# Expert results scattered to their tokens' rows as each tile ends, and token-stage steps moved into their own pair

## What was changed

Each result tile is sent by an indirect DMA from its buffer to rows of `expert_results` ordered by choice and token, and not stored by slots. The row number of every slot is worked out on the chip: the table `expert_marks` starts with numbers of spare rows, GpSimd scatters each token's row number (4 bytes) to its slot after it has scattered the token rows, and one plain load brings the table back to SBUF. After the last tile the results come back in eight plain DMAs, two or more to a chunk. Six small VectorE operations make the places in `expert_marks`. In the token stage the copies, the projection and the key and query steps of a pair are moved from the next pair of the loop to chunks 5 to 8 of the pair in which it is turned. The diff is cut to its core.

```diff
+            "spare_row": (TOPK * TPAD + np.arange(MT * P, dtype=np.int32)).reshape(P, MT),
+            "row_number": (np.arange(TOPK)[None, :, None] * TPAD + np.arange(TT)[None, None, :] * P
+                           + n[:, None, None]).astype(np.int32),
...
-    FINISH_AT, TURN_AT, COPY_AT, PROJECT_AT, K_AT, Q_AT, CLS_TURN_AT = 2, 3, 0, 1, 4, 7, 4
+    FINISH_AT, TURN_AT, COPY_AT, PROJECT_AT, K_AT, Q_AT, CLS_TURN_AT = 2, 3, 5, 6, 7, 8, 3
...
                 turn(pair, q)
-            if q >= 1 and chunk == PROJECT_AT:
-                project(pair - 1, q - 1)
+            if chunk == PROJECT_AT:
+                project(pair, q)
             if chunk == 0:
...
             step(n, n, n // CHUNKS)
-        project(PAIRS - 1, PAIRS - 1)
         turn(PAIRS, PAIRS)
...
-            if q >= 1 and chunk == COPY_AT:
-                batch_copies(pair - 1, q - 1)
-            if q >= 1 and chunk == Q_AT:
-                batch_q(pair - 1, q - 1)
+            if chunk == COPY_AT:
+                batch_copies(pair, q)
+            if chunk == Q_AT:
+                batch_q(pair, q)

         act.wait_ge(index_in, 32)
         by_pairs(act, step)
-        batch_copies(PAIRS - 1, PAIRS - 1)
-        batch_q(PAIRS - 1, PAIRS - 1)
...
             for h in range(2):
-                if q >= 1 and chunk == K_AT + h:
-                    batch_k(pair - 1, h)
+                if chunk == K_AT + h:
+                    batch_k(pair, h)

         by_pairs(dve, step)
         finish(PAIRS - 1, PAIRS - 1)
-        for b in (PAIRS - 1, PAIRS):
-            for h in range(2):
-                batch_k(b, h)
+        for h in range(2):
+            batch_k(PAIRS, h)
...
-    y_stored = [S(f"y_stored{i}") for i in range(4)]
-    gathered = [S(f"gathered{t}") for t in range(TT)]
+    mark = sb("mark", [P, TOPK, TT], I32)
+    mark_now = sb("mark_now", [P, MT], I32)
+    y_sent = [S(f"y_sent{i}") for i in range(4)]
+    marked, mark_set, mark_in, placed = S("marked"), S("mark_set"), S("mark_in"), S("placed")
+    back_in = [S(f"back_in{c}") for c in range(NC)]
...
+        sp.dma_start(mark[:, :, :], W["row_number"]).then_inc(mark_set, 16)
...

-        def store(i, j):
-            sp.wait_ge(y_done, i + 1)
-            sp.dma_start(ys[bass.ds(i * P, P), :], y[:, j, :]).then_inc(y_stored[j], 16)
-
-        by_tiles(sp, [(0, load), (3, store)])
+        for i in range(8):
+            load(i, i % 4)
+        sp.wait_ge(marked, 16 * TOPK * TT)
+        sp.dma_start(mark_now[:, :], marks.rearrange("(p i) c -> p (i c)", p=P)).then_inc(mark_in, 16)
+        for i in range(8, MT):
+            load(i, i % 4)
+        for j in range(4):
+            sp.wait_ge(y_sent[j], 16 * (MT // 4))
+        for c in range(NC):
+            full = min((c + 1) * 3, SHARE_T)
+            for k in range(TOPK):
+                at = k * TPAD
+                sp.dma_start(back[:, c * 3:full, k, :],
+                             results[at + c * TC:at + full * P, :].rearrange("(t p) e -> p t e", p=P)).then_inc(back_in[c], 16)
+                if c == NC - 1:
+                    sp.dma_start(back[0:TAIL, SHARE_T, k, :], results[at + SHARE_T * P:at + TOKENS, :]).then_inc(back_in[c], 16)
         flat = out.rearrange("b s e -> (b s) e")
...

-        for j in range(4):
-            pool.wait_ge(y_stored[j], 16 * (MT // 4))
-        pool.wait_ge(rows_set, 1)
+        pool.wait_ge(W["marks_clear"], 16)
+        pool.wait_ge(mark_set, 16)
+        pool.wait_ge(placed, 6)
         for t in range(TT):
             for k in range(TOPK):
                 n = tile_rows(t)
-                pool.indirect_dma_start(out=back[0:n, t, k, :], out_offset=None, in_=ys,
-                                        in_offset=bass.IndirectOffsetOnAxis(ap=slot[0:n, k, t, None], axis=0)
-                                        ).then_inc(gathered[t], 16)
+                pool.indirect_dma_start(out=marks, out_offset=bass.IndirectOffsetOnAxis(ap=mark_at[0:n, k, t, None], axis=0),
+                                        in_=mark[0:n, k, t, None], in_offset=None).then_inc(marked, 16)
+        pool.wait_ge(mark_in, 16)
+        for i in range(MT):
+            pool.wait_ge(y_done, i + 1)
+            pool.indirect_dma_start(out=results, out_offset=bass.IndirectOffsetOnAxis(
+                ap=mark_now[:, i, None], axis=0), in_=y[:, i % 4, :], in_offset=None).then_inc(y_sent[i % 4], 16)
         for c in range(NC):
...
+
+        dve.tensor_scalar(in_tiles[:, :, :], slot_f[:, :, :], 1.0 / P, None, ALU.mult).then_inc(placed, 1)
+        dve.tensor_scalar(mark_f[:, :, :], slot_f[:, :, :], float(MT), float(MT * P - 1), ALU.mult, ALU.add).then_inc(placed, 1)
+        dve.wait_ge(placed, 2)
+        dve.tensor_tensor(reached[:, :, :, :], W["iota"][:, None, None, :].to_broadcast([P, TOPK, TT, MT]),
+                          in_tiles[:, :, :, None].to_broadcast([P, TOPK, TT, MT]), ALU.is_le).then_inc(placed, 1)
+        dve.wait_ge(placed, 3)
+        dve.tensor_reduce(in_tiles[:, :, :], reached[:, :, :, :], AX_X, ALU.add).then_inc(placed, 1)
+        dve.wait_ge(placed, 4)
+        dve.scalar_tensor_tensor(out=mark_f[:, :, :], in0=in_tiles[:, :, :], scalar=-float(MT * P - 1), in1=mark_f[:, :, :],
+                                 op0=ALU.mult, op1=ALU.add).then_inc(placed, 1)
+        dve.wait_ge(placed, 5)
+        dve.tensor_copy(mark_at[:, :, :], mark_f[:, :, :]).then_inc(placed, 1)
...
             dve.wait_ge(y_mm, i + 1)
-            at_least(dve, y_stored[j], i // 4 * 16)
+            at_least(dve, y_sent[j], i // 4 * 16)
             dve.tensor_copy(y[:, j, :], psum[:, 6 + j % 2, 0:DIM]).then_inc(y_done, 1)
...
         for c in range(NC + 1):
             if c < NC:
+                dve.wait_ge(back_in[c], 16 * TOPK * (2 if c == NC - 1 else 1))
                 for t in range(c * 3, c * 3 + 3):
-                    dve.wait_ge(gathered[t], 16 * TOPK)
                     for k in range(TOPK):
                         dve.scalar_tensor_tensor(out=x_all[:, t, :], in0=back[:, t, k, :], scalar=share[:, t, k:k + 1],
...
-    ys = dram("expert_outputs", MT * P, DIM)
+    marks = nc.dram_tensor("expert_marks", (MT * P, 1), I32, kind="Internal").ap()
+    results = dram("expert_results", TOPK * TPAD + MT * P, DIM)
...
+            sp.dma_start(marks.rearrange("(p i) c -> p (i c)", p=P), a["spare_row"]).then_inc(marks_clear, 16)
             att1[0](sp)
             moe_p[0](sp)
```

More of the change, by code:

```diff
@@ L1144, in attention, with experts @@
     return program_sync, program_pool, program_tensor, program_scalar, program_vector, done
-def experts(nc, ctx, sem, W, x_all, xs, ys, out, attention_done):
+def experts(nc, ctx, sem, W, x_all, xs, marks, results, out, attention_done):
     sb = lambda n, shape, dt=F32: ctx.enter_context(nc.sbuf_tensor(f"moe_{n}", shape, dt))
@@ L1181, in experts @@
     slot = sb("slot", [P, TOPK, TT], I32)
+    in_tiles, mark_f = [sb(n, [P, TOPK, TT]) for n in ("in_tiles", "mark_f")]
+    reached = sb("reached", [P, TOPK, TT, MT])
+    mark_at = sb("mark_at", [P, TOPK, TT], I32)
     past = sb("past", [1, MT, EXPERTS])
@@ L1475, in experts @@
     return program_sync, program_pool, program_tensor, program_scalar, program_vector
-INPUTS = ["dft", "rank_row", "swaps", "ring_pos", "cls_pos", "causal", "spread", "own_v", "identity", "own", "before", "all_ones", "iota",
+INPUTS = ["dft", "rank_row", "swaps", "ring_pos", "cls_pos", "causal", "spread", "own_v", "identity", "own", "before", "all_ones", "iota", "row_number", "spare_row",
           "multiples", "not_past", "x", "cls", "w_tok", "b_tok",
@@ L1509, in build @@
         sb = lambda n, shape, dt=F32: ctx.enter_context(nc.sbuf_tensor(n, shape, dt))
-        fills_set, pads_set, loaded, xs_set, w1_in = (
+        fills_set, pads_set, loaded, xs_set, w1_in, marks_clear = (
             sem("fills_set"), sem("pads_set"), sem("loaded"), sem("xs_set"),
-            sem("w1_in"))
+            sem("w1_in"), sem("marks_clear"))
         loads = []
@@ L1569, in build @@
             w.update(shared)
-        moe.update(w2=a["w2"], w2_buf=w2_buf, back=back, xs_set=xs_set)
+        moe.update(w2=a["w2"], w2_buf=w2_buf, back=back, xs_set=xs_set, marks_clear=marks_clear, row_number=a["row_number"])
         with ExitStack() as second:
@@ L1580, in build @@
         att1 = attention(sem, "a1", layers[1], bufs, 1, raw, x_all, att0[-1])
-        moe_p = experts(nc, ctx, sem, moe, x_all, xs, ys, out, att1[-1])
+        moe_p = experts(nc, ctx, sem, moe, x_all, xs, marks, results, out, att1[-1])
         block = ctx.enter_context(nc.Block())
```

## What the kernel has to compute

```python
f = fftshift(fft2(images)); power = abs(crop(f, 192, 192))           # 64 x 3 images of 224 x 224
tokens = sort_by_radius(power).reshape(64, 16, 3 * 2304) @ W.T + b    # 16 rings
x = concat([cls, tokens], 1) + positions
x = layernorm(x + causal_attention(x))
h = layernorm(x, ln1); x = x + attention(h) @ proj_w.T + proj_b
t = layernorm(x, ln2).reshape(-1, 192)                                # 1088 x 192
top_val, top_idx = top_k(t @ gate_w.T + gate_b, 2); score = softmax(top_val)
for e in range(8):
    ye = gelu(t @ w1[e].T + b1[e]) @ w2[e].T + b2[e]                  # 192 -> 768 -> 192
    out = out + cw[:, e:e+1] * ye                                     # cw: score of e, 0 where not chosen
result = layernorm(x + out)
```

## Baseline

| | before |
|---|---|
| time, median of 3 (lowest to highest) | 905.45 us (904.2 to 921.55) |
| the profiled execution's own time | 905.87 us |
| its span | 904.0 us |
| TensorE matmul busy | 727.8 us (81%) |
| VectorE busy | 543.3 us (60%) |
| ScalarE busy | 429.9 us (48%) |
| GpSimd busy | 424.9 us (47%) |
| gathers of the token stage (L487), 144 | 144.2 us busy on GpSimd |
| last gathers (L1263), 18 | 17.0 us busy on GpSimd, idle 126.5 us before them |

### One profiled run, no edit

The page is one execution under the profiler, slowest core; times in us unless marked ns, Lnnn a source line. Parts: engine busy times, 40 slices in busy tenths (PEclk is TensorE's granted clock), DMA queues, the critical chain, the costliest instruction groups (busy, mean ns, idle before and its releaser), DMA issues.

```text
span 904.0 us, 16616 instructions
## 1 busy us (share of the span) xinstructions
PE 727.8 (81%) x5697; PEld 624.5 (69%) x5698; DVE 543.3 (60%) x1003; ACT 429.9 (48%) x821; POOL 424.9 (47%) x363
## 2 busy tenths in 40 slices
PE   5999999999999403988899997996998637999920
PEld 4888888888888303977888886764576626999920
DVE  3899999999999313445555554686797421222224
ACT  1777777777777603444444442232242104555500
POOL 4577777777777307777777750003002170000044
PEclk9999999999999856899999996597999557999975
DMA  9854458845788176555555546000005621111112
GB/s 227 215 141 117 133 147 223 234 143 142 194 236 302 38 211 202 143 152 144 152 153 149 155 126 177 1 2 1 1 2 212 191 89 39 52 52 51 45 55 69
DMA packets 81353, 115.66 MB, mean 128 GB/s; under 512 B 10999, under 2 KB 61148, under 8 KB 80924
## 3 DMA queue, kind: packets, MB, share of 16 engines
q1 hardware_dynamic: 69918, 81.84, 32.0%
q0 software_dynamic: 11392, 33.24, 13.0%
HBM read 91.75 MB, written 23.30 MB: 127 GB/s over the span
## 4 chain that ended last, share of the span: by engine, by line
PE 44%; POOL 20%; DVE 18%; issue 9%; DMA 5%; ACT 2%; DVEq 0%; SPq 0%; POOLq 0%; ACTq 0%
POOL rows L487 15%; PE ps L288 10%; PE psum L1328 6%; DVE folded L360 4%; PE psum L1315 4%; DVE fold L367 4%; PE ps L300 4%; PE ps L297 4%; PE psum L893 3%; DVE uv L377 3%; DMA power_table<-power 2%; PE psum L1318 2%; POOL power L1263 2%; POOL expert_inputs L1254 2%; PE psum L914 2%
## 5 line engine op out<-in xcount | busy, mean ns | idle before, releaser
L546 PE MATMUL psum<-power,tT 128*128 128x192 f32 x864 | 159.5, 338 | 68.1 <-DVE tT L659 67.9
L546 PEld LDWEIGHTS psum<-power,tT 128*128 128x128 f32 x864 | 143.5, 195 | 81.3 <-issue 47.3
L288 PE MATMUL ps<-dft,fold 112*112 112x97 f32 x1536 | 169.6, 264 | 19.2 <-POOL fold L255 11.2
L288 PEld LDWEIGHTS ps<-dft,fold 112*112 112x112 f32 x1536 | 163.8, 179 | 27.8 <-DVE folded L360 14.7
L487 POOL DMA_INDIRECT rows<-power_table,rank_row x144 | 144.2, 1001 | 70.7 <-issue 43.0
L262 POOL TENSOR_TENSOR ss<-uv 97x388 f32<-97x388 f32 x96 | 118.6, 1256 | 77.9 <-ACT uv L328 77.9
L596 ACT ACTIVATE scaled<-rows,swaps 128x384 f32<-128x384 f32 x144 | 80.7, 607 | 126.9 <-DMA rows<-power_table,rank_row 119.4
L659 DVE SCALAR_TENSOR_TENSOR tT<-rows,swaps,scaled 128x384 f32<-128x384 f32 x144 | 82.7, 617 | 82.9 <-ACT scaled L596 82.5
L360 DVE TENSOR_TENSOR folded<-ps,far 112x388 f32<-112x388 f32 x192 | 98.6, 554 | 17.5 <-ACT far L316 17.4
L255 POOL TENSOR_TENSOR fold<-img 112x896 f32<-112x896 f32 x48 | 102.8, 2142 | 12.3 <-DMA img<-in_x 7.4
L377 DVE TENSOR_TENSOR uv<-ps,odd 97x388 f32<-97x388 f32 x192 | 98.6, 555 | 14.0 <-ACT odd L321 12.4
(11 more groups left out here) (156 smaller groups left out, 912.6 us busy)
## 6 DMA issues: line engine op xcount, KB each, us to landing
img<-in_x SPq DMA_DIRECT2D x48, 784.0 KB, 5.2
power_table<-power SPq DMA_DIRECT2D x16, 576.0 KB
power<-in_w_tok SPq DMA_DIRECT2D x3, 1728.0 KB, 10.3
power_table<-power SPq DMA_DIRECT2D x1, 4656.0 KB
power<-in_w SPq DMA_DIRECT2D x8, 579.0 KB, 7.6
power<-in_w SPq DMA_DIRECT2D x4, 1152.0 KB, 10.8
rows<-power_table,rank_row POOLq DMA_INDIRECT x144, 3.1
expert_inputs<-zeros SPq DMA_DIRECT2D x1, 2304.0 KB, 9.5
```

The lines of the kernel that those rows point to most:

```text
L288: last = pe.matmul(ps1[0:HALF, j % 2, i, col:col + FREQ], fold[:, j // UPG % FOLD_RING, part, x0:x0 + HALF], dft[:, part * FREQ:(part + 1) ...
L546: last = pe.matmul(ps[:, q % 2, 0:DIM], points[:, j % SWAPPED, c, s].rearrange("p h b -> p (h b)"), wt[:, c, s, chunk, :], start=(chunk == ...
```

## A guess before measuring

The prediction took POOL's gathers to pace the token stage and hold up the kernel's end, with TensorE bounding the tile loop. Savings of about 3 us and 11 us, together 14 of 905.45, gave 891 us, range 884 to 900.

## On the chip

Change in run time: -1.5%.

| | before | after |
|---|---|---|
| time, median (lowest to highest) | 907.3 us (904.2 to 921.55), 4 runs | 892.88 us (890.52 to 909.42), 4 runs |
| ratio to before | | 0.9846, 95% interval 0.9805 to 0.9888 |
| profiled execution, its span | 905.87 us, 904.0 us | 893.64 us, 891.8 us |
| GpSimd busy | 424.9 us | 452.7 us |

The kernel is 1.5% faster, some 14 us by the ratio. A second comparison on another chip gave 893.53 us beside 907.64 us, ratio 0.9845 (0.9802 to 0.9888).

What follows compares the result with a forecast made beforehand.

Steps and rivals of the forecast that it cites:

- the end of the kernel: From the last store to the span's end: 18 gathers replaced by one scatter and plain reloads, span ending near 893, 11 us less.
- the end of the token stage: After the last ring matmul: pair 7's projection (1.77 us) and key multiplications (2.88 us) move inside the stage, saving about 3 us.
- one scatter and a reload: At the kernel's end: scatter 0.91 us on POOL, 2.3 to land, reload 3, waits 0.6; first chunk there at about 872.5.
- VectorE's sums: At the kernel's end, no longer hidden under gathers: three chunks of 3.9 us each and one normalisation of 1 us, ending at 885.2.
- the rest: At the kernel's end, the stretch from 896.52 to the span's end at 904.0, claimed to stay as it was.
- The roots behind the gathers: At the kernel's end: POOL's inverse roots wait behind the 18 gathers, which hold POOL until 890.37; no separate size given.
- The marks: Expert stage: 18 mark scatters add 16 us and their waits to POOL; four result buffers cover that, tile loop stays TensorE-bound.
- the way in which the time would have gone up: Mark scatters taking twice as long as row scatters, TensorE waiting some 15 us, moved steps stalling it: about 909 us; slower 0.05.

## Looking back

### Why the prediction was right

The change made the kernel 1.5% faster (907.3 to 892.88 us, ratio 0.9846, interval 0.9805 to 0.9888). The main cause is the end of the kernel: from the last result copy to the end of the span 38.8 us became 28.9 us, because 18 indirect gathers, issued one after the other by GpSimd over 22 us, gave way to one scatter and plain reloads, which had the first chunk there 6.9 us after the start of that copy. The smaller part is the end of the token stage, 19.5 us that became 14.8. The prediction named both and forecast 891 us. That the number came so near is in part luck: GpSimd's longer drain (2.0 us), which it did not count, was offset by an earlier high clock of TensorE in two places (1.7 and 1.4 us), which it did not count either.

- **The end of the kernel, forecast 11 us less, measured 9.9.** The forecast replaced the gathers by one scatter and a reload and let VectorE's sums stand open behind them. These steps came as forecast: the first chunk was there 6.5 us after the end of the last result copy (6.9 forecast), and VectorE's sums stood in the open for 12.5 us without a pause (12.7 forecast). What was mis-sized is the rest, which was to stay at 7.5 us and took 9.5: GpSimd's closing drain ends last in both kernels, and it grew from 6.89 to 8.85 us with 24 more indirect DMAs. With the roots taken off GpSimd, so that its drain runs early, the changed kernel's tail fell to 25.3 us.
- **The roots behind the gathers** were named as part of the delay: GpSimd made the inverse roots of the last layernorm only after its gathers. They were the smaller part. Moving them alone to ScalarE and VectorE, with the gathers left, gave the kernel before 6.1 us (ratio 0.9933, interval 0.9913 to 0.9952) and a tail of 34.0 us instead of 38.8, and 2.5 of these 4.8 us are the drain, which the change did not move. With the roots moved in both kernels the scattered results still shortened the tail from 34.0 to 25.3 us.
- **The end of the token stage, forecast 3 us less, measured 4.7 in the profile.** The moved steps alone, in the kernel before, gave 3.8 us (ratio 0.9958, interval 0.9929 to 0.9987). The forecast took away the second-last pair's projection and keys (4.65 us) and added the last pair's finish, turn and copies (1.5 to 2.5 us; measured 1.7). It did not count that the last projection also runs faster (2.01 us after 3.71, granted clock 1.00 after 0.50), which goes with a pause of TensorE ahead of it of 0.9 and no longer 2.8 us. Without these 1.7 us the gain is the 3.0 forecast; and they vary, as in the four profiles with the old steps the stretch took 18.2 to 19.5 us, in the eight with the moved ones 14.7 to 15.1.
- **The marks cost nothing, as forecast**, and the way in which the time would have gone up did not occur: a scatter of 4 bytes a row took 958 ns on GpSimd and 2.2 us to land, like one of 768 bytes a row, and none of the 24 result copies waited for a result buffer. The room is small: with the marks sent twice the tile loop grew by 19.3 us.
- **Not forecast: 1.4 us in the tile loop.** TensorE's clock rose sooner in it. Whether this belongs to the change is not shown. With the six small VectorE operations moved behind the bias sums the loop took 141.2 us instead of 139.5, with them added to the kernel before alone 142.0. But the kernel before with the moved token steps alone, whose expert stage is unchanged, also had the early rise (loop 140.4 us, 141.0 before).

In the two profiled executions the terms add up: first gather 1.9 us later, the gathers 1.8 us longer (both within the spread of the other profiles), token stage's end -4.7, attention 0.1 longer, tile loop -1.5, tail -9.9: -12.3, and the spans differ by 12.2.

### What to carry to other kernels

A step that can start only when the last tile is done should be one DMA deep: move the data-dependent addressing to the producer, where it hides under the next tile, and let the end use plain transfers. Before giving GpSimd more indirect DMAs, look at what its own last instruction holds up: its closing drain gets longer with each of them, and other engines can do its last small operations, so that the drain runs early. And when steps are moved along a loop, compare what stands after the last iteration; the loop's pace here was set by the gathers either way.

### What the runs showed of the hardware

- GpSimd's closing drain took 6.89 us in a kernel with 188 indirect DMAs, 8.85 with 212 and 10.33 with 230, the same to within 4 ns between kernels with equal numbers, and it set the end of the span in all of these, which have the last roots on GpSimd. With the roots elsewhere and 212 indirect DMAs it took 9.11 us and ended long before the span.
- A scatter of 128 rows by an indirect DMA occupied GpSimd for 0.96 us and the next followed 0.30 us later, whether a row had 4 or 768 bytes.
- TensorE, idle for 14.4 to 16.8 us ahead of the tile loop, had its high clock back 4.5 to 5.3 us after the first row transpose in six profiles and 7.5 to 7.7 us after it in four, and the length of the idle time did not tell which (early after 16.62 us, late after 14.99). Kept busy with constant matmuls until 1.05 us before the rows came, it started the loop at the high clock, and the loop took 138.1 us instead of 139.5.
